# A graph layer on one core: the first small product of a node group as one float32 product, without its split

### Which function is being tuned?

```python
def _L0_gnn_ref(x, edge_index, edge_attr, ...):
    xn = layernorm(x, g1, b1)
    msg = jax.nn.relu(xn[src] + edge_attr)
    aggr = jax.ops.segment_sum(msg, dst, num_segments=N)
    h = (1.0 + eps_gin) * xn + aggr
    h = jax.nn.relu(h @ Wg1 + bg1) @ Wg2 + bg2        # h @ Wg1: 128x128 weights
    x = x + h
    xn2 = layernorm(x, g2, b2)
    f = jax.nn.gelu(xn2 @ Wf1 + bf1, approximate=False) @ Wf2 + bf2
    return x + f
h = jnp.maximum(_layernorm(x, axis=-1), 0.0)
x = x + _L0_gnn_ref(h, edge_index, edge_attr_128, ...)
```

### What was edited?

The high and low tiles of z and of Wg1 go, and with them the subtraction on VectorE in every group and two instructions of the preparation. ScalarE's copy now writes a float32 tile `zT`, and one float32 product takes the place of the three float32r products. Those who waited for the low part (the product, and the reuse of the PSUM bank) wait for the copy instead.

```diff
-        wg1_hi = sb("wg1_hi", [P, P], f32r)
-        wg1_lo = sb("wg1_lo", [P, P], f32r)
...
-        zT_hi = sb("zT_hi", [P, ROWS], f32r)
-        zT_lo = sb("zT_lo", [P, ROWS], f32r)
+        zT = sb("zT", [P, ROWS])
...
-                    nc.scalar.activation(zT_hi[:, :], ps_zy[:, :], ACT.Copy).then_inc(n_zT, 1)
+                    nc.scalar.activation(zT[:, :], ps_zy[:, :], ACT.Copy).then_inc(n_zT, 1)
...
-            nc.vector.tensor_copy(wg1_hi[:, :], wg1[:, :])
...
-            nc.vector.tensor_tensor(wg1_lo[:, :], wg1[:, :], wg1_hi[:, :].bitcast(f32), ALU.subtract)
...
-                if gin:
-
-                    g = gin
-                    dve.wait_ge(n_zT, g.done())
-                    if g.low >= 1:
-                        dve.wait_ge(n_psa, g.done(back=1))
-                    nc.vector.tensor_tensor(zT_lo[:, :], ps_zy[:, :], zT_hi[:, :].bitcast(f32), ALU.subtract).then_inc(n_zlo, 1)
...
-                    pe.wait_ge(n_zlo, g.after(3).done())
+                    pe.wait_ge(n_zT, g.after(3).done())
...
-                        pe.wait_ge(n_zlo, g.done(back=1))
+                        pe.wait_ge(n_zT, g.done(back=1))
...
-                    pe.wait_ge(n_zlo, g.done())
+                    pe.wait_ge(n_zT, g.done())
...
-                    nc.tensor.matmul(ps_a[:, :], wg1_hi[:, :], zT_hi[:, :], start=True, stop=False)
-                    nc.tensor.matmul(ps_a[:, :], wg1_lo[:, :], zT_hi[:, :], start=False, stop=False)
-                    nc.tensor.matmul(ps_a[:, :], wg1_hi[:, :], zT_lo[:, :], start=False, stop=True).then_inc(n_psa, 1)
+                    nc.tensor.matmul(ps_a[:, :], wg1[:, :], zT[:, :], start=True, stop=True).then_inc(n_psa, 1)
```

More of the change, by code:

```diff
@@ L213, in gnn_layer @@
         n_var1, n_var2, n_w, n_r12, n_h, n_z = (sem(n) for n in ("n_var1", "n_var2", "n_w", "n_r12", "n_h", "n_z"))
-        n_psz, n_zT, n_psa, n_aT, n_psg, n_x2, n_gelu_hi, n_gelu_lo, n_zlo = (sem(n) for n in ("n_psz", "n_zT", "n_psa", "n_aT", "n_psg", "n_x2", "n_gelu_hi", "n_gelu_lo", "n_zlo"))
+        n_psz, n_zT, n_psa, n_aT, n_psg, n_x2, n_gelu_hi, n_gelu_lo = (sem(n) for n in ("n_psz", "n_zT", "n_psa", "n_aT", "n_psg", "n_x2", "n_gelu_hi", "n_gelu_lo"))
         n_raw3, n_mv3, n_var3, n_r3, n_nb3, n_xn2, n_res = (sem(n) for n in ("n_raw3", "n_mv3", "n_var3", "n_r3", "n_nb3", "n_xn2", "n_res"))
```

### What did one profiled run look like?

How to read it: one execution, slowest core, us unless ns; L and a number is a source line. 1 busy time by engine, 2 the same in 40 slices (tenths; PEclk the granted TensorE clock), 3 DMA queues, 4 the chain that set the end, 5 groups by cost and what they waited for, 6 DMA issues and landing times.

```text
span 1350.2 us, 26020 instructions
## 1 busy us (share of the span) xinstructions
PE 1100.5 (82%) x5566; PEld 857.9 (64%) x5566; DVE 1133.1 (84%) x5128; ACT 915.0 (68%) x1967; POOL 1127.0 (83%) x1192
## 2 busy tenths in 40 slices
PE   0777567550007999999999999999999999999998
PEld 0777567550005777777777777777777777777775
DVE  4999666760008999999999999999999999999993
ACT  2444222310006888889888888988888898888885
POOL 5717888866656999999999999999999999999996
PEclk9888766775558999999999999999999999999999
DMA  8995444422321222222222222222222222222221
GB/s 287 401 381 132 73 87 75 73 28 25 27 19 50 94 71 93 74 89 86 77 93 70 93 73 90 85 78 93 70 93 74 89 83 80 93 70 93 75 81 39
DMA packets 85985, 130.30 MB, mean 97 GB/s; under 512 B 20318, under 2 KB 34023, under 8 KB 85944
## 3 DMA queue, kind: packets, MB, share of 16 engines
q1 hardware_dynamic: 65080, 117.00, 25.6%
q0 software_dynamic: 20864, 12.85, 7.0%
HBM read 71.47 MB, written 58.30 MB: 96 GB/s over the span
## 4 chain that ended last, share of the span: by engine, by line
DVE 51%; issue 25%; POOL 14%; DMA 5%; PE 2%; ACT 1%; DVEq 1%; SPq 0%; POOLq 0%; ACTq 0%
POOL aggregate_table L391 10%; DVE raw L774 6%; DVE w L805 5%; DVE z L831 5%; DVE raw L798 5%; DVE raw L749 5%; DVE y L733 4%; DMA aggregate_table<-sums,where_i 4%; POOL xs L377 3%; DVE x L744 3%; DVE mv L762 3%; DVE mv L787 3%; DVE mv L812 2%; DVE var L792 1%; DVE same L628 1%
## 5 line engine op out<-in xcount | busy, mean ns | idle before, releaser
L503 ACT ACTIVATE hT<-ps_h,bf_all 128x512 f32<-128x512 f32 x392 | 270.8, 692 | 7.0 <-PE ps_h L895 1.0
L407 POOL TENSOR_TENSOR hT_lo<-hT,hT_hi 128x512 fp32r<-128x512 f32 x196 | 246.6, 1280 | 3.3 <-ACT hT_hi L508 3.3
L391 POOL DMA_INDIRECT aggregate_table<-sums,where_i x100 | 163.8, 1638 | 91.7 <-issue 33.5
L439 POOL TENSOR_SCALAR xn<-x,r,nb 128x128 f32<-128x128 f32 x392 | 206.3, 538 | 19.8 <-POOL nb L433 19.8
L831 DVE SCALAR_TENSOR_TENSOR z<-w,r,tab 128x128 f32<-128x128 f32 x392 | 119.6, 364 | 102.4 <-DMA tab<-aggregate_table 102.1
L910 PE MATMUL ps_y<-hT,wf 128*128 128x512 f32 x392 | 200.4, 593 | 1.3 <-ACT hT L503 1.3
L424 POOL TENSOR_TENSOR r<-var,neg_half 128x8 f32<-128x8 f32 x98 | 162.8, 1661 | 17.9 <-DVE var L768 8.6
L895 PE MATMUL ps_h<-xT_hi,wf_hi 128*128 128x512 f32 x392 | 170.8, 436 | 1.0 <-DVE xT_lo L757 1.0
L895 PE MATMUL ps_h<-xT_lo,wf_hi 128*128 128x512 f32 x392 | 155.3, 396 | 0.0
L895 PE MATMUL ps_h<-xT_hi,wf_lo 128*128 128x512 f32 x392 | 154.5, 394 | 0.0
L877 PE MATMUL ps_zy<-ident,z 128*128 128x128 f32 x392 | 59.7, 275 | 110.5 <-DVE z L831 110.5
(11 more groups left out here) (116 smaller groups left out, 2882.3 us busy)
## 6 DMA issues: line engine op xcount, KB each, us to landing
aggregate_table<-fill_rows SPq DMA_DIRECT2D x25, 1024.0 KB, 12.9
xn<-x_dram SPq DMA_DIRECT2D x98, 256.0 KB, 2.9
tab<-aggregate_table SPq DMA_DIRECT2D x98, 256.0 KB, 2.7
out_dram<-y SPq DMA_DIRECT2D x98, 256.0 KB, 2.0
dst_row_i<-dst_dram SPq DMA_DIRECT2D x24, 256.0 KB, 4.2
attr<-edge_attr_dram SPq DMA_DIRECT2D x24, 256.0 KB, 5.0
xs<-x_dram,src_i POOLq DMA_INDIRECT x100, 4.7
aggregate_table<-sums,where_i POOLq DMA_INDIRECT x100, 3.3
```

Source lines behind the costliest of these rows:

```text
L391: nc.gpsimd.indirect_dma_start(table, bass.IndirectOffsetOnAxis(where_i[k][0:parts, j:j + 1], 0), sums[k][0:parts, j, :], None, compute_op ...
L407: nc.gpsimd.tensor_tensor(hT_lo[:, c, :], hT[:, c, :], hT_hi[:, c, :].bitcast(f32), ALU.subtract).then_inc(n_gelu_lo, 1)
L439: last_xn2 = nc.gpsimd.tensor_scalar(xn2[g.slot(2)][:, j, :], x2[g.slot(2)][:, j, :], r3[:, j:j + 1], nb3[:, j:j + 1], ALU.mult, ALU.add)
L503: nc.scalar.activation(hT[:, c, :], ps_h[c % 3][:, :], ACT.Gelu, bias=bf1_all[:, c:c + 1]).then_inc(n_gelu, 1)
```

### How fast was the old version?

| | before |
|---|---|
| median of 3 runs | 1353.12 us (1352.47 to 1353.77) |
| profiled execution: its time / its span | 1352.18 us / 1350.2 us |
| busy over the whole span | TensorE 82%, VectorE 84%, ScalarE 68%, GpSimd 83% |
| busy from 500 to 1300 us (800 us of node stage) | TensorE 788.55, VectorE 791.20, ScalarE 709.06, GpSimd 741.73 us |
| granted TensorE clock in that stretch | 1.00 |

### What happened to the run time?

The edit saved 1.7% of the run time.

The changed kernel takes 1330.44 us (median of 4 runs, 1329.76 to 1330.72), the kernel before 1353.44 us (median of 4 runs, 1352.47 to 1354.48). The ratio is 0.9829, with a 95% interval of 0.9812 to 0.9846: 23.0 us less, or 23.0/98 = 0.235 us a group.

The account below looks back on a forecast made before the run. The prediction took VectorE to bound the node stage at 9.41 us a group and TensorE afterwards, at 9.20 us or a little more. Counting 0.16 us in each of 98 groups, 16 us off 1353 gave 1337 us, range 1329 to 1350.

Parts of the forecast that it names:

- TensorE would become the bound at 9.20 us a group: Node stage: the unsplit product starts without waiting for the low part, TensorE gains 0.21 us per group and then bounds.
- Small waits would come back and leave 0.16 of the 0.21 us a group: Node stage: with GpSimd close behind TensorE, small waits return, so 0.16 us per group is counted, times 98 = 16 us.
- VectorE's queue as a whole was full and bounded the loop, with a need of 9.31 us that falls to 8.64 us: Node stage: VectorE, busy 791.2 of 800 us, bounds the loop; the change takes out one pass of 0.67 us per group.
- GpSimd's wait of 0.3 us for the second variance would vanish, with a need near 9.0 us behind it: Node stage: GpSimd waits for a variance behind the removed pass; that 0.3 us should vanish, leaving its need near 9.0 us.
- The way to a slower kernel, in which the gap of TensorE only moves to another wait (1369 us): Before the small product: TensorE's gap moves to the transposes, it pays 0.16 us more per group; slower, chance 0.07.

### Why was the prediction right, and where its account was not?

The forecast was 1337 us with a range of 1329 to 1350 us, faster; the time is 1330.44 us. The side, the range and the engine that bounds afterwards were right. The account of what bound before was not.

- **TensorE would become the bound at 9.20 us a group: right.** The float32 product has 0.85 to 0.86 us in TensorE's queue. The three float32r products have 0.70 us when nothing holds them; before the change they cost 1.06 us, because TensorE waited 0.26 us for the low part and the first product behind that wait took 0.34 us in the queue in the place of 0.23. After the change the period in the timeline is 909.22 - 900.02 = 9.20 us, with no wait that lengthens a slot of TensorE. That the float32 product holds the changed kernel back was shown by the kernel with three float32r products and no VectorE pass, which took 1324.56 us. With the pass and the split product kept, but VectorE's hold shortened, TensorE reached the 9.04 us a group of the split product (1317.75 us). The Trainium skill (FP8 and Floating Point Precision, "TensorE Precision Notes") says that true float32 makes four passes through the array; the trace agrees in size, with 0.86 us against 0.23 us for one float32r product, 3.7 times as much.
- **Small waits would come back and leave 0.16 of the 0.21 us a group: wrong, and 4.9 of the 6.6 us by which the forecast was too high.** None came back on TensorE. The rest is that the period before was a little longer than taken: the forecast counted 85 groups in 800 us, 9.41 us each, where the median distance from one small product to the next is 9.44 us before and 9.20 us after.
- **VectorE's queue as a whole was full and bounded the loop, with a need of 9.31 us that falls to 8.64 us: wrong as an account; that it led to the right side was luck.** Busy time was read as work. VectorE's 128x4 variance took 1.02 us (median) because it was held until GpSimd's residual addition ended; after the change it took 0.16 us, and VectorE's busy time per group is 712.02/87 = 8.18 us. By the forecast's sum a pass costs the same wherever it stands. A pass of the same size, added to the changed kernel at a place where VectorE has time to spare, cost 1.5 us (1331.97 us); in its old place it cost 24.5 us (1354.96 us). The removed pass happened to stand where it counted.
- **GpSimd's wait of 0.3 us for the second variance would vanish, with a need near 9.0 us behind it: the wait did, the need was set too low.** The sum took GpSimd's busy time and its 0.20 us wait for its own result, and left out two short pauses in its queue, together 15.1 us in 85 groups or 0.18 us a group; with them the need is 9.11 us. With no pass and the split product GpSimd ran at 9.13 us from one residual addition to the next.
- **The way to a slower kernel, in which the gap of TensorE only moves to another wait (1369 us): it did not happen**, since the pass was gone and all that TensorE waits for came earlier. With the pass put back the gap did move, to the transposes that wait for GpSimd's rows, yet the time was that of the kernel before, 1354.96 us, since TensorE had the room for its added 0.16 us: it had waited over 0.3 us in each group.

The main cause: the removed VectorE pass stood in a loop between VectorE and GpSimd that took the whole period of 9.40 us. GpSimd's residual addition held VectorE's variance; behind the variance stood the statistics, the pass and the second variance in VectorE's queue; for the second variance GpSimd's root (the variance to the power of -1/2) waited, and the next residual addition stands behind that root in GpSimd's queue. With the pass alone put back in its old place, and neither TensorE's product nor any other instruction waiting for it, the kernel took 1354.96 us, so the whole gain of 23 us hangs on the pass and not on TensorE's earlier start. The float32 product gives nothing: it sets where the gain ends. The loop itself could be opened without the change: the variance moved behind the statistics in VectorE's queue, with no work left out, brought the kernel before to 1317.75 us. Why the hold comes about stays open in part: the variance computed from one input, in the place of two, was held just as long.

### What carries over to other kernels?

When a small instruction takes many times as long as others of its size, look at what the neighbouring engine ends at the same moment: its time is a hold, and an engine that is "99% busy" may have nearly a microsecond to spare in every period. Moving such an instruction behind one that is not held can bring more than taking real work out: here 1317.75 us against 1330.44. Where several engines stand within a few per cent of each other, work out each one's need without its waits and holds, but with the short pauses between its instructions: the highest need that is left, here TensorE's, is where the gain ends, and a product that frees one engine but takes 0.16 us more of that one gives part of the gain away. And busy time does not tell whether TensorE is the bound: it read 800.00 of 800 us in five kernels whose periods ran from 9.05 to 9.43 us.

### What did the runs show of the hardware?

- VectorE's 128x4 variance was held until GpSimd's 128x512 addition from SBUF ended, in a form with two inputs in SBUF (median 1019 ns) and, unexpectedly, in a form with one (1010 ns); free, it takes 0.16 us. The four statistics of 128x128 on VectorE that ran in the same place took 0.84 us beside the addition and 0.86 us otherwise, so they were not held.
- Whether there is a hold depends on when VectorE comes to the variance. In the kernel before it began the variance 0.33 us behind the start of the addition and was held; in the changed kernel, delayed by ScalarE, it began 1.24 us behind it, as the addition ended, and the variance took 0.16 us. With the three float32r products in the place of the float32 one, and the same instructions on VectorE and GpSimd, VectorE came early and the hold was back (median 1034 ns).
